# Graph attention layer, 16 heads: order of the loads and stores between attention and the output projection, and the banks of the projection

**Profile.** How to read it: one execution, slowest core, us unless ns; L and a number is a source line. 1 busy time by engine, 2 the same in 40 slices (tenths; PEclk the granted TensorE clock), 3 DMA queues, 4 the chain that set the end, 5 groups by cost and what they waited for, 6 DMA issues and landing times.

```text
span 2666.7 us, 87445 instructions
## 1 busy us (share of the span) xinstructions
PE 2594.5 (97%) x36620; PEld 2222.5 (83%) x36620; DVE 2372.9 (89%) x4456; ACT 2081.4 (78%) x1998; POOL 142.6 (5%) x149
## 2 busy tenths in 40 slices
PE   7999996999999999999999999999999999899998
PEld 3555555999999999999999999999999999744443
DVE  6777778999999999999999999999999998666666
ACT  5656656899999999999999999999999999522222
POOL 3342003000000000000000000000000000000000
PEclk9999998999999999999999999999999999999999
DMA  8786672121111112111111111211111111455554
GB/s 240 208 216 175 166 178 60 32 45 32 37 40 37 37 32 45 32 37 44 33 36 36 41 36 33 44 33 37 41 36 36 33 40 25 114 142 149 158 145 130
DMA packets 319529, 204.68 MB, mean 77 GB/s; under 512 B 280848, under 2 KB 281360, under 8 KB 315280
## 3 DMA queue, kind: packets, MB, share of 16 engines
q1 hardware_dynamic: 298512, 127.21, 20.4%
q0 software_dynamic: 7040, 41.95, 7.1%
q10 hardware_dynamic: 13824, 33.56, 3.3%
HBM read 164.13 MB, written 55.31 MB: 82 GB/s over the span
## 4 chain that ended last, share of the span: by engine, by line
PE 69%; issue 18%; DMA 7%; ACT 2%; POOL 2%; DVE 2%; SPq 1%; ACTq 0%; POOLq 0%; DVEq 0%
PE ps L965 68%; DMA adj_in<-in_adj 6%; ACT adj_in L438 1%; POOL adj_odd L344 1%; SPq L313 1%; ACT state L503 0%; POOL rstd L420 0%; ACT seq_o L455 0%; PE ps L902 0%; POOL vbuf L397 0%; DMA adjT<-in_L_gnn_W_seq 0%; PE ps L903 0%; PE ps L904 0%; POOL rhs L404 0%; ACT adjT L448 0%
## 5 line engine op out<-in xcount | busy, mean ns | idle before, releaser
L503 ACT ACTIVATE state<-s1row,s 128x1024 int8<-128x1024 f32 x1536 | 1617.4, 1137 | 45.5 <-PE ps L965 45.5
L965 PE MATMUL ps<-rhs,state 128*128 128x130 f16 x16384 | 1221.3, 220 | 16.7 <-DVE neg L720 16.7
L965 PE MATMUL ps<-rhs,neg 128*128 128x130 f16 x16384 | 1222.9, 220 | 1.8 <-DVE neg L720 1.8
L965 PEld LDWEIGHTS ps<-rhs,state 128*128 128x128 fp8e4 x16384 | 1004.6, 97 | 17.4 <-issue 17.3
L965 PEld LDWEIGHTS ps<-rhs,neg 128*128 128x128 fp8e4 x16384 | 1004.6, 97 | 2.1 <-issue 2.0
L705 DVE SCALAR_TENSOR_TENSOR state<-state,adjT 128x512 uint32<-128x512 uint32 x1024 | 705.0, 689 | 28.6 <-ACT state L503 26.1
L720 DVE TENSOR_SCALAR neg<-state 128x1024 uint16<-128x1024 uint16 x1024 | 428.3, 424 | 0.0
L692 DVE TENSOR_SCALAR state<-s1row,s 128x1024 uint8<-128x1024 f32 x512 | 384.4, 751 | 0.0
L902 PE MATMUL ps<-w_hi,xT_hi 128*128 128x512 f16 x512 | 195.9, 383 | 24.5 <-DVE xT_lo L588 19.6
L902 PE MATMUL ps<-o_w,hT_hi 128*128 128x512 f16 x512 | 194.8, 380 | 11.7 <-DMA hT_lo<-hid_d 11.7
L528 ACT ACTIVATE ev<-ps 128x1040 f32<-128x1040 f32 x128 | 132.8, 1038 | 90.3 <-PE ps L965 90.3
(11 more groups left out here) (95 smaller groups left out, 1697.4 us busy)
## 6 DMA issues: line engine op xcount, KB each, us to landing
s1row<-s_d SPq DMA_DIRECT2D x63, 512.0 KB, 4.2
xin<-in_x SPq DMA_DIRECT2D x32, 512.0 KB, 5.1
adj_in<-in_adj POOLq DMA_DIRECT2D x16, 1024.0 KB, 14.8
adj_odd<-in_adj POOLq DMA_DIRECT2D x16, 1024.0 KB, 10.4
seq_d<-seq_o ACTq DMA_DIRECT2D x64, 256.0 KB, 4.5
hid_d<-vbuf SPq DMA_DIRECT2D x128, 128.0 KB, 2.4
xres<-in_x SPq DMA_DIRECT2D x32, 512.0 KB, 5.0
out<-ybuf ACTq DMA_DIRECT2D x32, 512.0 KB, 5.1
```

The lines of the kernel that those rows point to most:

```text
L503: nc.scalar.activation(state[:, slot, jj, :].bitcast(I8), s1row[:, slot_row, :], ACT.Sign, scale=-1.0, bias=ns2[:, head, j:j + 1]).then_in ...
L965: return nc.tensor.matmul(ps[:, k, br * V2:(br + 1) * V2], m[:, sl, jj, k * P:(k + 1) * P].bitcast(F8), rhs[:, par, j, br, :], start=start ...
```

**Starting point.**

| what | us |
|---|---|
| time before, median of 3 runs (2667.39 to 2672.56) | 2667.69 |
| the profiled execution's own time | 2668.46 |
| its span | 2666.7 |
| TensorE busy | 2594.5 (97%) |
| VectorE busy | 2372.9 (89%) |
| ScalarE busy | 2081.4 (78%) |

**Task.**

```python
# N=4096 nodes, D=1024, H=16 heads of 64
seq = (x @ W_seq).reshape(N, H, 64)
score1 = einsum('nhd,d->hn', seq, a1); score2 = einsum('nhd,d->hn', seq, a2)
scores = leaky_relu(score1[:, :, None] + score2[:, None, :], 0.2)
scores = scores + (1.0 - adj)[None] * -65500.0
attn = softmax(scores, axis=-1)
hidden = einsum('hij,jhd->ihd', attn, seq).reshape(N, D)
out = layernorm(x + elu(hidden @ W_out + b_out))
```

**Change tried.** SyncE's order around the last two groups is another one. Before: store of group 62, load of `o_w`, load of `b_row`, rows of output tiles 0 and 1, store of group 63. After: load of `o_w`, rows of output tiles 0 and 1, load of `b_row`, stores of groups 62 and 63. The row loads are now issued behind the wait for all eight pairs, which before stood ahead of `b_row` alone. The output projection writes PSUM's banks 0 to 3 in place of 4 to 7, and its first matmul waits for the first of the last group's two evacuations instead of both.

```diff
         proj_ps = [ps[:, 4 + b, :] for b in range(4)]
+        out_ps = [ps[:, b, :] for b in range(4)]
...
-            for g in range(G - 2 * NB + 1, G):
+            for g in range(G - 2 * NB + 1, G - 1):
                 if g + 5 < G:
                     next_stage(g, (g + 5) // NB, (g + 5) % NB)
                 store_hidden((g - 1) // NB, (g - 1) % NB, g - 1)
                 if g + 2 < G:
                     next_row(g, g % 2)
-            sp.wait_ge(s.neg_made, NQ * (G - 1) + KT // 2)
-            sp.dma_start(o_w[:, :, :, :], wo_d.rearrange("i k p c -> p i k c")).then_inc(s.wo_loaded, DMA)
-            sp.wait_ge(s.neg_made, NQ * (G - 1) + KT)
-            sp.dma_start(b_row[:, :], b_out.partition_broadcast(P)).then_inc(s.b_loaded, DMA)
...
+            sp.wait_ge(s.neg_made, NQ * (G - 1) + KT // 2)
+            sp.dma_start(o_w[:, :, :, :], wo_d.rearrange("i k p c -> p i k c")).then_inc(s.wo_loaded, DMA)
             sp.wait_ge(s.hid_stored, 2 * (G - NB + 1) * DMA)
+            sp.wait_ge(s.neg_made, NQ * (G - 1) + KT)
             load_out(0, 0)
             load_out(1, 1)
-            store_hidden(H - 1, NB - 1, G - 1)
+            sp.dma_start(b_row[:, :], b_out.partition_broadcast(P)).then_inc(s.b_loaded, DMA)
+            for g in range(G - 2, G):
+                store_hidden(g // NB, g % NB, g)
             sp.wait_ge(s.hid_stored, 2 * G * DMA)
...
-                    nc.vector.scalar_tensor_tensor(out=zbuf[:, u, cs], in0=proj_ps[2 * u + n],
+                    nc.vector.scalar_tensor_tensor(out=zbuf[:, u, cs], in0=out_ps[2 * u + n],
...
-            def project(bank, lhs_hi, lhs_lo, r_hi, r_lo, n, arriving=False):
+            def project(bank, lhs_hi, lhs_lo, r_hi, r_lo, n, arriving=False, into=proj_ps):
...
-                    nc.tensor.matmul(proj_ps[bank], hi, r_hi[:, k, cs], start=(k == 0), stop=False)
+                    nc.tensor.matmul(into[bank], hi, r_hi[:, k, cs], start=(k == 0), stop=False)
...
-                    project(2 * u + n, hT_hi[:, u, :], hT_lo[:, u, :], o_hi, o_lo, n)\
+                    project(2 * u + n, hT_hi[:, u, :], hT_lo[:, u, :], o_hi, o_lo, n, into=out_ps)\
                         .then_inc(s.o_written, 1)
...
-            pe.wait_ge(s.bank_free, 2 * (G + 1))
+            pe.wait_ge(s.bank_free, 2 * G + 1)
             pe.wait_ge(s.wo_loaded, DMA)
```

More of the change, by code:

```diff
@@ L901, in project @@
                         pe.wait_ge(s.w_split, k + 1)
-                    nc.tensor.matmul(proj_ps[bank], hi, r_hi[:, k, cs], start=(k == 0), stop=False)
-                    nc.tensor.matmul(proj_ps[bank], hi, r_lo[:, k, cs], start=False, stop=False)
-                    last = nc.tensor.matmul(proj_ps[bank], lo, r_hi[:, k, cs], start=False,
+                    nc.tensor.matmul(into[bank], hi, r_hi[:, k, cs], start=(k == 0), stop=False)
+                    nc.tensor.matmul(into[bank], hi, r_lo[:, k, cs], start=False, stop=False)
+                    last = nc.tensor.matmul(into[bank], lo, r_hi[:, k, cs], start=False,
                                             stop=(k == KT - 1))
```

**Estimate beforehand.** TensorE was taken to set the end, everything behind its pause moving with it. Saving 11.5 us of pause and 1.5 us of clock, sum 13.0 us, gave 2,655 us, range 2,652.5 to 2,661.

**Effect.** The edit saved 0.57% of the run time.

| what | before | after |
|---|---|---|
| median, us (5 runs each) | 2667.69 (2665.62 to 2672.56) | 2656.52 (2655.74 to 2657.18) |
| ratio after to before, 95% interval | | 0.9943 (0.993 to 0.9956) |
| span of the profiled execution, us | 2666.7 | 2653.9 |
| start of attention's last matmuls, us | 2312.03 | 2312.73 |
| from there to the end of the span, us | 354.7 | 341.2 |

The change makes the kernel faster, by 0.6% by the ratio of the comparison. That ratio is not the one of the two medians: these differ by 11.2 us, a ratio of 0.9958 that lies just outside the interval, while 0.9943 of the time before would be 15.2 us less. Between the two lie the traces. The profiled spans differ by 12.8 us.

What follows compares the result with a forecast made beforehand.

Steps and rivals of the forecast that it cites:

- 11.5 us of pause: Between attention and projection: TensorE's pause of 11.65 us should go to about 0.1, saving 11.5 us.
- 1.5 us of clock: First projection matmuls, 2324.08 to 2330 us: about 1.5 us lost at a granted clock below full, saved without a pause.
- losses that did not come: After the change: possible slowdowns from the 4 MB write, tile 2's rows and VectorE's lag; a few tenths allowed.
- the weights issued about 23 us and the rows about 20 us earlier: SyncE's loads around the last two groups: weights start about 23 us earlier, rows about 20 us earlier.
- 12.4 us even when issued early: Row loads before the projection: even at the same 12.4 us they land near 2304, before attention ends.
- the way round the second evacuation: Projection start: TensorE can start after the first four banks' evacuation at 2311.74, not the second's end at 2313.5.
- What might have taken some back: 4 MB written during the last masks, tile 2's rows behind a store, VectorE 1.6 us behind; none exceeds its slack.
- held by the last group's store: Tile 2's rows wait for that store, its data finished at 2319.2; TensorE wants the rows by about 2333.
- The strongest way to a slower kernel: Transfers slow the last masks and TensorE waits at tile 2, some 2,673 us; slower by over 0.2%: chance 0.03.

**Why the prediction was right in its mechanism and short in its size.**

**The main cause.** The 4 MB load of the output weights stood in SyncE's order behind a store whose data, the last group but one, VectorE finished only at 2305.4 us, near the end of the last group's masks, and the transposed rows of output tile 0 stood behind the weights. TensorE, which sets the end, therefore stood still for 11.65 us between attention and the projection. With nothing changed but the place of the weight load (issued 23 us earlier relative to the end of attention) the pause went from 11.65 to 1.18 us, and the kernel took 2655.4 us (median of five runs, 2654.5 to 2663.8), ratio 0.9947 to before. The whole change took 2656.5 us against 2667.7, ratio 0.9943.

**The step that missed: the size of what is saved, and with it the low end of the range.** The forecast added 11.5 us of pause and 1.5 us of clock to 13.0 us, hence 2655 us. From the end of attention on, the traces show 13.5 us less. Both terms were too small. For the pause it took the idle time of 11.65 us and left 0.1 of it; but that idle time begins at the modelled end of attention's last matmuls, and from their start to that of the projection's first matmul it went from 12.05 to 0.23 us, 11.8 us saved. The clock term was 1.6 to 1.7 us. The rest of the error lies outside the sum. By the ratio of the comparison, 0.9943, the time saved is 15.2 us: 2652.48 us of the 2667.69 before, a hair below the range of 2652.5 to 2661, with an interval of 2649.0 to 2656.0. The range left 6 us for losses that did not come and 2.5 us for everything that could make the kernel faster than forecast, and gave no source for the 2.5; yet the start of attention, which the change does not touch, moved by 6.8 us between six traces, and 14 further runs of the kernel before lay between 2664.8 and 2676.1 us. Why the ratio shows 1.7 us more than the traces stays open: the two medians differ by only 11.2 us, and by 12.5 with the median of those 14 runs, 2669.0. These differences are as large as the 1.5 us between the median of 2656.5 us and the forecast, so that closeness is partly luck.

**The pause, forecast as 11.5 us.** The idle time of 11.65 us is gone whole. The forecast had the weights issued about 23 us and the rows about 20 us earlier; counted from the start of the span it was 22.6 and 19.5, relative to the end of attention 23.3 and 20.2.

**The reason for the pause.** The forecast moved both loads and did not say which of them counted. It let the rows need 12.4 us even when issued early. In the changed kernel they landed 7.2 us after their issue. They needed 12.4 us only right behind the weights: with the weights alone moved out of the way they landed 6.3 us after their issue, and SyncE was held 0.64 us rather than 4.45 by the issue of `b_row` ahead of them. The Trainium skill, in "DMA: Bandwidth & Descriptors", section "Queues, rings and completion order", says that SyncE's transfers share one ring on each DMA engine, whose descriptors are consumed in ring order; the two row times, 12.4 and 6.3 us, agree with it.

**The banks.** Forecast as the way round the second evacuation; they are worth about 1.3 us, and only with the loads early. Alone they gave a ratio of 1.0 (0.9987 to 1.0013), with a pause of 11.64 us; the new order with the old banks left a pause of 1.13 us.

**The clock, forecast as 1.5 us.** Before, the first eight matmuls of the projection took 3.32 us, most of them 425 ns each, at a granted clock of 0.51, the lower of its two levels (1.2 GHz). At the 216 ns of the level of 2.4 GHz eight take 1.73 us, so the clock cost 1.6 us. With the pause filled by 50 matmuls that nobody reads, the clock stayed at 1.00 and the stretch from the end of attention became 1.7 us shorter, with the start of the projection where it had been. The Trainium skill, in "TensorE: Matmul & The Clock Gate", section "What's actually happening", says that the array's clock is gated to half when TensorE has been idle; the trace agrees for the pause of 11.65 us, and in the pause of 1.13 us the clock stayed at 1.00.

**What might have taken some back.** Nothing did. In the 20 us up to 2300 TensorE makes 356 matmuls of attention in both traces, with and without the transfers beside them, and from the mask of pair 3 to that of pair 7 it is 8.19 us before and 8.18 after, so the last group's masks were not slowed. Tile 2's rows were issued at 2325.58 and had landed by 2330.0, 3.7 us before TensorE wanted them. The forecast saw them held by the last group's store; the wait that ended last was another, for VectorE's use of tile 0's `xres`, 0.7 us behind the store's landing. VectorE reached tile 0 without idling, 1.6 us behind, and had caught up by the tile's second half. The strongest way to a slower kernel had both of these in it, slowed masks and a wait at tile 2, and neither happened.

**What to carry to other kernels.**

Where one engine issues loads and stores in program order, look not only at which load a wait ends on but at what stands in front of it in the same queue: moving a large transfer ahead of a store that waits for late data can remove nearly all of a pause (11.65 to 1.18 us here), while the small load named by the wait stays where it was. A wait that is not the last one to end, such as the evacuation here, gives nothing until the longer one is gone. A saved pause is counted from start to start of the matmuls around it, not by the idle time alone. A change of half a per cent is best judged in the trace, from a mark just ahead of the changed stage, when stages before it vary by as much from one execution to the next.

**What the runs showed of the hardware.**

- A transfer of 4 MB in the queue does not only delay the landing of what follows it. It also holds the issuing engine: `b_row`'s issue right behind it took 4.45 us and 0.64 us without it, the first transpose's 5.97 and 1.35 us. With the 4 MB issued 8 us ahead and still under way, in the changed kernel, the first two transposes' issues took 1.68 and 3.49 us.
- A pause of TensorE of 1.13 us left the granted clock at 1.00. One of 11.65 us brought it to the lower level: the eight matmuls of 512 columns that followed took 3.32 us, at 0.51.
- 4 MB written to SBUF at up to some 400 GB/s beside masks on VectorE and ScalarE and matmuls on TensorE slowed none of them visibly: in 20 us 356 matmuls with and without, VectorE 16.5 us and ScalarE 18.8 us busy in both.
